# Where in a head the row maxima and the next projection stand

**Profile.** The page is one execution under the profiler, slowest core; times in us unless marked ns, Lnnn a source line. Parts: engine busy times, 40 slices in busy tenths (PEclk is TensorE's granted clock), DMA queues, the critical chain, the costliest instruction groups (busy, mean ns, idle before and its releaser), DMA issues. The chain is left out here.

```text
span 1233.5 us, 26674 instructions
## 1 busy us (share of the span) xinstructions
PE 1084.8 (88%) x10564; PEld 864.2 (70%) x10564; DVE 868.5 (70%) x1528; ACT 775.6 (63%) x964; POOL 694.7 (56%) x576
## 2 busy tenths in 40 slices
PE   1465789999999999999999999999998597999997
PEld 1344468777787877878777777787786475777775
DVE  6555667778766788767887878768671365788787
ACT  1223047667565776757767767567778375778775
POOL 0011058788777887878888888778788920000000
PEclk9888579899888999989999999899999798999999
DMA  6043660624607064270642724607352456040200
GB/s 233 3 150 119 126 126 9 137 58 88 138 7 145 15 131 100 47 144 19 127 104 43 144 57 89 136 10 140 79 131 87 154 173 103 1 77 20 58 10 9
DMA packets 125919, 109.51 MB, mean 89 GB/s; under 512 B 103097, under 2 KB 107714, under 8 KB 118882
## 3 DMA queue, kind: packets, MB, share of 16 engines
q1 hardware_dynamic: 125794, 107.80, 39.0%
HBM read 38.38 MB, written 18.94 MB: 46 GB/s over the span
## 5 line engine op out<-in xcount | busy, mean ns | idle before, releaser
L375 POOL TENSOR_TENSOR prob_lo<-prob,prob_hi 128x512 f16<-128x512 f32 (+1 forms) x480 | 553.1, 1172 | 108.8 <-ACT prob L752 104.0
L523 DVE TENSOR_REDUCE mxp<-psB 128x1 f32<-128x512 f32 (+3 forms) x640 | 348.6, 604 | 119.1 <-PE psB L946 64.2
L751 ACT ACTIVATE prob_hi<-psA 128x1024 f16<-128x1024 f32 (+1 forms) x288 | 280.7, 975 | 163.4 <-PE psA L972 98.6
L752 ACT ACTIVATE prob<-psA 128x1024 f32<-128x1024 f32 (+1 forms) x288 | 279.8, 972 | 0.0
L969 PE MATMUL psA<-Qx,Kx 69*128 69x512 f32 (+3 forms) x640 | 246.9, 390 | 24.8 <-ACT prob L752 24.7
L999 PE MATMUL psB<-v,prob_hi 128*128 128x65 f16 x2176 | 239.3, 196 | 14.9 <-issue 13.7
L999 PEld LDWEIGHTS psB<-v,prob_hi 128*128 128x128 f16 x2176 | 205.0, 98 | 62.0 <-issue 51.1
L1001 PE MATMUL psB<-v,prob_hi 128*128 128x64 f16 x2176 | 238.2, 198 | 0.0
L1003 PE MATMUL psB<-v,prob_lo 128*128 128x65 f16 x2176 | 236.9, 194 | 0.0
L972 PE MATMUL psA<-Ql,Kl 128*128 128x512 f32 (+3 forms) x640 | 235.1, 377 | 0.0
L941 PE MATMUL psB<-Kx,Qx 68*128 68x512 f32 (+3 forms) x640 | 215.1, 438 | 15.0 <-DMA Qx<-qk_parts 15.0
(11 more groups left out here) (179 smaller groups left out, 1538.3 us busy)
## 6 DMA issues: line engine op xcount, KB each, us to landing
Kl<-qk_parts SPq DMA_DIRECT2D x32, 512.0 KB, 9.7
Ql<-qk_parts SPq DMA_DIRECT2D x32, 512.0 KB, 9.8
Kx<-qk_parts SPq DMA_DIRECT2D x16, 512.0 KB
Qx<-qk_parts SPq DMA_DIRECT2D x16, 512.0 KB
v<-v_scratch SPq DMA_DIRECT2D x32, 256.0 KB, 5.8
att_scratch<-att SPq DMA_DIRECT2D x16, 512.0 KB, 7.7
v_scratch<-prob_hi SPq DMA_DIRECT2D x16, 256.0 KB, 2.1
v_scratch<-prob_lo SPq DMA_DIRECT2D x16, 256.0 KB, 2.3
```

What stands on the lines that cost most here:

```text
L375: engine.tensor_tensor(strip(prob_lo, h, j), prob[:, j % 4, c0:c1], strip(prob_hi, h, j), ALU.subtract).then_inc(s_pl[LOW_BY[j]], 1)
L523: red = dve.tensor_reduce(mxp[:, qt, k0 // TB:k0 // TB + 1], ring(k)[:, col:col + w], AX.X, ALU.max)
L751: act.activation(prob_hi[:, 2 * n:2 * n + 2, :].rearrange("p a b -> p (a b)")[:, c0:c1], scores, ACT.Exp)
L752: act.activation(prob[:, 2 * (p % 2):2 * (p % 2) + 2, :].rearrange("p a b -> p (a b)")[:, c0:c1], scores, ACT.Exp).then_inc(s_exp, 1)
```

**Timings so far.**

| what | value |
|---|---|
| time, median of 3 (lowest to highest) | 1247.33 us (1233.04 to 1247.76) |
| profiled execution, its span | 1235.31 us, 1233.5 us |
| mean granted TensorE clock | 0.935 |
| busy: PE, DVE, ACT, POOL | 88%, 70%, 63%, 56% |
| from the first to the last negation of row maxima (155.8 to 920.7 us), 15 heads | 51.0 us a head, 2.8 us a pair |
| granted clock in the 13 stretches of 50 us from 250 to 900 us | 1.00 in seven, 0.99, 0.96, 0.93, 0.91, 0.90 and 0.83 in the others |

**Reference program.**

```python
h = _layernorm(x) * (1 + ca) + sa
q, k, v = split(h @ w_qkv + b_qkv)                 # 16 heads x 3 x 64
q, k = q*cos + rotate_half(q)*sin, k*cos + rotate_half(k)*sin
scores = where(causal, q @ k.T / sqrt(192) + alibi, -1e9)
x = x + ga * (softmax(scores) @ v @ w_out + b_out)
h = _layernorm(x) * (1 + cb) + sb
w = sigmoid(h @ Wg + bg); w = w * (w > 0.5)
x = x + gb * sum_e(w[:, e] * (relu(h @ W1[e] + b1[e]) @ W2[e] + b2[e]))
```

**Patch.** The maxima begin in pair 0 instead of pair 1. The eight projected halves, two in each of the pairs 13 to 16, stand now at 13, 14, 14, 15, 15, 16, 16, 17. Sums, casts and low parts follow one pair later than before (the sum of a block in the pair of its second half, the cast one pair after, the low part two pairs after), so the last cast and two low parts fall into the first pairs of the next head.

```diff
-MAX_FROM, MAX_TO = 1, 13
+MAX_FROM, MAX_TO = 0, 13
 TURN_AT = MAX_TO
-PROJ_FROM = 13
+PROJ_AT = [13, 14, 14, 15, 15, 16, 16, 17]
...
-            TURN_AT if _kind == "turn" else PROJ_FROM + _m // 2].append(_k)
+            TURN_AT if _kind == "turn" else PROJ_AT[_m]].append(_k)
...
-HIGH_AT = [PROJ_FROM + b + 1 for b in range(NB)]
-LOW_AT = [min(PROJ_FROM + b + 2, NPAIR - 1) for b in range(NB)]
+SUM_AT = [PROJ_AT[2 * b + 1] for b in range(NB)]
+HIGH_AT = [PROJ_AT[2 * b + 1] + 1 for b in range(NB)]
+LOW_AT = [PROJ_AT[2 * b + 1] + 2 for b in range(NB)]
+
+def blocks_at(at, p, h, projecting, projected):
+    return ([(h.plus(2), b) for b in range(NB) if projected and at[b] == p + NPAIR] +
+            [(h.plus(3), b) for b in range(NB) if projecting and at[b] == p])
...
 # VectorE, at the end of a pair
-                    if projecting:
-                        for b in range(NB):
-                            if LOW_AT[b] == p:
-                                low_block(h.plus(3), b)
+                    for g, b in blocks_at(LOW_AT, p, h, projecting, attend and placing):
+                        low_block(g, b)
...
 # ScalarE, at the start of a pair
-                    if projecting:
-                        for b in range(NB):
-                            if HIGH_AT[b] == p:
-                                high(h.plus(3), b)
-                        if p == SPLIT_AT:
-                            weights_high(h.plus(3))
+                    for g, b in blocks_at(HIGH_AT, p, h, projecting, attend and placing):
+                        high(g, b)
+                    if projecting and p == SPLIT_AT:
+                        weights_high(h.plus(3))
...
 # GpSimd, at the end of a pair
-                    if projecting:
-                        if p == SPLIT_AT:
-                            projection_weights_low(h.plus(3))
-                        if 0 <= p - PROJ_FROM < NB:
-                            sum_block(h.plus(3), p - PROJ_FROM)
+                    if projecting and p == SPLIT_AT:
+                        projection_weights_low(h.plus(3))
+                    for g, b in blocks_at(SUM_AT, p, h, projecting, attend and placing):
+                        sum_block(g, b)
```

**After the run.** Run time went up by 2.2%.

The changed kernel takes 1271.15 us (median of 4 runs, 1269.74 to 1275.22); the kernel before took 1247.55 us in the same comparison. The ratio is 1.0221, with a 95% interval of 1.0141 to 1.0301: slower, while the interval leaves open whether by more than 2%. The profiled execution took 1275.22 us, and its granted clock is 0.911 where the kernel before had 0.935. From the first to the last negation of the row maxima (157.8 to 960.4 us) a head now takes 53.5 us instead of 51.0, and 15 x 2.5 us is 38 us, nearly all of the 40 us between the two profiled spans.

The account below looks back on a forecast made before the run. TensorE was taken to bound the attention heads. From 1247 us, 25 us of its waits given back and 10 us of clock made 1247 - 25 - 10 = 1212 us, range 1186 to 1240 us.

Parts of the forecast that it names:

- The waits that were to go: Heads' ends: TensorE's 21.0 us wait for ScalarE goes, casts finding GpSimd's sums ready; 25 of 34.7 us back, both waits together.
- The low parts leaving the place ahead of the reciprocal: VectorE at a head's end: low parts (1.76 us) no longer precede the last block's reciprocal, easing TensorE's 13.7 us wait.
- the price of VectorE's first pair: Next head's first pair: VectorE gets up to one low part (0.9 us) and three or four reductions, so 25 of 34.7 us.
- The other step that failed: the clock: Half-clock stretches, about 24 us lost in the profile: fewer waits may give back 10 us.
- The way to be slower that I named: Head starts: maxima before Qx's load, 15 heads wait up to 2.8 us, 42 us plus 12 us clock: 1276 us; slower 0.06.

**Why the prediction was wrong.**

The main cause of the slower time is a new wait. VectorE's first work in each of 13 heads holds back the normalise of the head's first block (the division that frees the one bank in which TensorE sums), and TensorE waits 1.9 us for it, in front of the weighted sum of the second block. This costs time in two ways. TensorE's clock falls to half behind each of these waits, for 7 to 14 us: with the wait filled by matmuls that do nothing, the changed kernel took 1224.9 us instead of 1271.2, with the mean clock of the heads at 1.00 instead of 0.91. And the head is longer even at full clock: 50.8 us with the wait filled, 49.6 us in the kernel before, some 16 us in 13 heads. The kernel before paid for its clock too, but in its profiled execution in five heads only, which took 54.2 us (four) and 57.0 us (one), some 26 us more than at full clock. So of the 40 us between the two profiled spans about 16 are the longer head, and most of the rest is half clock in 13 heads instead of five.

I forecast 1212 us, faster by 35 us, from 25 us of waits given back and 10 us of clock. Point by point:

- **The waits that were to go.** ScalarE's standstill in front of the casts was to end and TensorE's 21.0 us wait for ScalarE with it. That mechanism was right for TensorE: its wait fell to 1.2 us. The casts themselves still wait 1.1 us each (1.4 before), so the shorter way through GpSimd's sum was oversized; what helped was the maxima filling the first pair, for with them alone moved the wait fell to 6.5 us. But to count idle time given back as time gained was wrong: with the maxima alone moved, TensorE's waits for ScalarE, at the first weighted sum and for Qx fell from 35.7 to 23.7 us in all, and a head at full clock became only 0.1 us shorter (49.6 to 49.5 us). Why so little is not shown.
- **The low parts leaving the place ahead of the reciprocal.** This was to free the 13.7 us at a head's first weighted sum. They didn't leave it: the low part of block 1 moved into the place that those of blocks 2 and 3 had left. It took 1.77 us, where the two together had taken 1.76 us, and the wait stayed at 12.2 us.
- **The step that failed: the price of VectorE's first pair.** I took "up to one low part (0.9 us) and three or four reductions" as a loss of some 10 us out of 34.7 us. In that pair the low part takes 1.64 us, while GpSimd subtracts at the same time, and with the reductions (1.94 us) and a strip's low part (1.39 us) it stands ahead of the normalise of the head's first block, for which TensorE waits 25.0 us. I had looked at the normalise that ends a head and not at the one that comes next in the same queue. With the low parts of blocks 2 and 3 put behind that normalise and nothing else changed, the wait was 4.7 us, the clock of the heads 0.99, and the kernel took 1222.8 us. That this is near the forecast and inside its range is luck: the clock gave it, while a head at full clock still took 50.5 us.
- **The other step that failed: the clock.** I expected fewer waits to give back 10 us. The sum of TensorE's open waits hardly moved (37 us before, 41 us after, from 200 to 980 us), and yet what the granted clock lacks to full speed, summed over slices of 1 us, rose from 29 to 67 us. At a head's start two waits of 1.1 us, 2.3 us apart, had become one of 1.0 us and one of 1.9 us. That length at one place counts more than the sum is what the other runs point to: with the maxima put back and the projection left spread, a single wait of 2.0 us at another place was followed by half clock in 11 of 13 heads (1261.6 us). Half clock also came with the load of Qx, an operand of the maxima, where TensorE waited 2.6 us for it (once in each of four kernels), and not where it waited 1.0 us (in the kernel before). Before the change the clock fell at 5 of 13 head starts, so I saw that waits cost clock, but I priced it by the sum of the waits and not by their length at one place.
- **The way to be slower that I named.** Late transfers of Qx were to hold up the maxima in 15 heads. They did so once, for 2.6 us. The time of that rival, 1276 us, was nearly met, by another mechanism: only its rise of the clock's loss was real, and larger than its 12 us. With the maxima moved alone in the kernel before, late loads cost 5.1 us in 7 heads, and that kernel still took 1222.3 us.

Of the change's two halves, the maxima in the first pair alone took the median from 1246.4 to 1222.3 us, most of it because the clock fell less often; at like clock they bring some 4 to 8 us. The spread projection alone makes a head shorter at full clock (48.9 us against 49.6), but its wait of 2.0 us brings the clock down in most heads. Together they ask for VectorE in the same first pairs, and a head is longer at full clock than before (50.5 to 50.8 us). What stays open is how the clock judges a wait: all 13 waits of 1.9 us and 11 of 13 of 2.0 us were followed by half clock, and two of 1.1 us close together only 5 times in 13. With the maxima moved alone, the run that was traced (1211.3 us) shows none behind its waits of 0.7 to 1.1 us, but two other runs of it took 1233 and 1237 us at a clock of 0.93. No run here varied the length alone.

**What to carry to other kernels.**

When work moves to another place in an engine's order, list every instruction behind the new place that frees a buffer for the busiest engine, up to the next such point, and price the moved work by what it takes beside the neighbours that run then. Price a new wait of the matmul engine by the granted clock behind it as well, not only by its length: here 25 us of waits had 46 us hanging on them, and the sum of the waits hardly moved. Compare two kernels also on stretches at the same clock: only there did it show that the changed head is longer by 1.2 us with fewer open waits. A wait that can't be removed may be worth filling, and a run with the wait filled by useless matmuls tells the cost of the clock from the rest.

**What the runs showed of the hardware.**

**Useless work made the kernel faster.** 28 matmuls of 128 columns in each of 13 heads, 1.74 us each time, took 46 us off the time, because the granted clock then never fell to its lower level between 200 and 870 us. The rows show two levels, 1.00 and 0.50 of 2.4 GHz, and slices in between only where one passes into the other: matmuls of 512 columns start 0.23 us apart at the upper level (491.04 and 491.27 us) and 0.43 us apart at the lower (505.20 and 505.63 us). The Trainium skill, "TensorE: Matmul & The Clock Gate", section "What's actually happening", says that "the default state is throttled, and activity releases the throttle"; the run with the filled wait agrees, with 1.00 in place of 0.91.

**VectorE's subtractions stretch beside GpSimd's, its reductions don't.** A low part of a strip (128x512) took 0.68 us at 489.92 us, where it began ahead of GpSimd's next instruction, and 1.39 us at 494.61 us. GpSimd's rows at that time:

```profile
490.07 1.66 POOL L853 TENSOR_TENSOR qk<-qk,rope_sin 128x512 f32<-128x512 f32 x1 [1.29 <-DVE rope_sin L514]
...
494.29 2.72 POOL L386 TENSOR_TENSOR prob_lo<-prob,prob_hi 128x512 f16<-128x512 f32 x2 [1.49 <-ACT prob L761]
```

In the first case it was GpSimd's sum that took longer (1.66 us; the one at 486.19 us took 1.28 us), in the second VectorE's low part. Over the whole kernel the strips' low parts of 128x512 on VectorE went from 0.84 to 1.12 us on average with the change, and the reductions of 128x512 stayed at 0.68 us. The Trainium skill, "SBUF — State Buffer", section "Who interferes with whom", says that a VectorE instruction with two inputs in SBUF contends with a GpSimd instruction that reads SBUF, that the order of issue decides which of the two is held up, and that reductions never contend. These rows agree with the first two; the reductions here read PSUM, so that they keep their time does not test the third.
